# Expert rows turned by VectorE, their token numbers kept beside the sums, and blocks closed without GpSimd's drain

## The edit

The three blocks are opened with `no_gpsimd_drain=True`. The scattered row loses its extra columns and is written in another order of its columns; a slot's rows are loaded by four DMAs, each into 32 partitions, so that VectorE's transposition of squares of 32 by 32 gives the whole transposition, and TensorE then reads each half of it as 4 runs of 32 with gaps. TensorE's `turn_rows` and ScalarE's `keep_rows` are gone. The token's number travels in an extra column of the sums.

```diff
-        block = ctx.enter_context(nc.Block())
+        block = ctx.enter_context(nc.Block(no_gpsimd_drain=True))
...
# scale_rows, ScalarE
-            last = nc.scalar.activation(self.row[:, odd, t, :D], self.xf[:, t], ACT.Copy, scale=self.score[:, 1, t:t + 1])
+            last = nc.scalar.activation(self.row[:, odd, t].rearrange("p (a c j) -> p c a j", c=DC, j=SQUARE),
+                                        self.xf[:, t].rearrange("p (c a j) -> p c a j", c=DC, j=SQUARE),
+                                        ACT.Copy, scale=self.score[:, 1, t:t + 1])
...
# choose, VectorE
-        wait(dve, self.rows_scattered[odd], 16 * BT * batch)
-        nc.vector.tensor_copy(self.row[:, odd, :, D], self.token[:, odd]).then_inc(self.token_made, 1)
...
-        total = b.sb("total", [P, 2, BT, D])
+        total = b.sb("total", [P, 2, BT, RECORD])
-        rows = b.sb("rows_in", [P, ROW_RING, RECORD])
-        sums = b.sb("sums_in", [P, SUM_RING, D])
+        rows = b.sb("rows_in", [P, ROW_RING, D])
+        sums = b.sb("sums_in", [P, SUM_RING, RECORD])
...
# load_rows, SyncE
                 if j >= ROW_RING:
                     sp.wait_ge(rows_turned, j - ROW_RING + 1)
-                    sp.wait_ge(targets_made, j - ROW_RING + 1)
                 start = sp.value_load(source_i[0:1, j:j + 1], min_val=0, max_val=EXPERTS * REGION - P)
-                sp.dma_start(rows[:, j % ROW_RING], scratch["rows"][bass.ds(start, P)]).then_inc(
-                    rows_in[j % ROW_RING], 16)
+                squares = scratch["rows"][bass.ds(start, P)].rearrange("(b i) (a x) -> a i b x", i=SQUARE, x=DC * SQUARE)
+                for a in range(P // SQUARE):
+                    sp.dma_start(rows[a * SQUARE:(a + 1) * SQUARE, j % ROW_RING].rearrange(
+                        "i (b x) -> i b x", x=DC * SQUARE), squares[a]).then_inc(rows_in[j % ROW_RING], 16)
...
# TensorE
-            def turn_rows(j):
...
-                for c in range(DC):
-                    last = nc.tensor.transpose(front_ps[:, 0, c * P:(c + 1) * P],
-                                               rows[:, j % ROW_RING, c * P:(c + 1) * P], ident[:])
-                last.then_inc(rows_turned, 1)
+            def row_chunk(j, c):
+                return rows_t[:, j % 2].rearrange("p (b c i) -> p c b i", c=DC, i=SQUARE)[:, c]
...
-                                                rows_t[:, j % 2, c * P:(c + 1) * P],
+                                                row_chunk(j, c),
...
             for j in range(SLOTS):
                 expert_gate(j + 1)
-                turn_rows(j + 2)
                 expert_up(j + 1)
                 expert_down(j)
...
# ScalarE
-            def keep_rows(j):
...
-                nc.scalar.copy(rows_t[:, j % 2], front_ps[:, 0, :D]).then_inc(rows_t_kept, 1)
...
# VectorE
                 if t == 0:
                     wait(dve, sums_scattered[odd], 16 * BT * batch)
+                    nc.vector.tensor_scalar(total[:, odd, :, D], token[:, odd], -2.0 * BLOCK, None,
+                                            ALU.add).then_inc(token_used, 1)
...
+            def turn_rows(j):
+                if j >= SLOTS:
+                    return
+                dve.wait_ge(rows_in[j % ROW_RING], 16 * P // SQUARE * (j // ROW_RING + 1))
+                if j >= 2:
+                    dve.wait_ge(up_done, TILES + j - 1)
+                nc.vector.transpose(rows_t[:, j % 2], rows[:, j % ROW_RING]).then_inc(rows_turned, 1)
...
                 add_shared(i, 0, odd, batch)
+                if nxt is None:
+                    turn_rows(0)
                 add_shared(i, 1, odd, batch)
...
                 if nxt is None:
+                    turn_rows(1)
                     times_up(BLOCKS, 0)
...
                 nc.vector.tensor_copy(target_i[:, j % 2:j % 2 + 1],
-                                      rows[:, j % ROW_RING, D:D + 1]).then_inc(targets_made, 1)
+                                      sums[:, j % SUM_RING, D:D + 1]).then_inc(targets_made, 1)
...
             for j in range(SLOTS):
+                turn_rows(j + 2)
                 if j + 1 < SLOTS:
                     times_up(BLOCKS, j + 1)
```

More of the change, by code:

```diff
@@ L60 @@
 RECORD = D + 16
+SQUARE = 32
 def wait(eng, semaphore, value):
@@ L610, in __init__ @@
         self.xf_t = b.sb("xf_t", [P, 2, DC, BLOCK])
-        self.row = b.sb("row", [P, 2, BT, RECORD])
+        self.row = b.sb("row", [P, 2, BT, D])
         self.stats = b.sb("stats", [P, BT, 6])
@@ L650, in __init__ @@
         self.pool_step = b.sem("pool_step")
-        self.top_made, self.tanh_made, self.score_made, self.row_made, self.token_made = (
-            b.sem("top_made"), b.sem("tanh_made"), b.sem("score_made"), b.sem("row_made"), b.sem("token_made"))
+        self.top_made, self.tanh_made, self.score_made, self.row_made, self.token_used = (
+            b.sem("top_made"), b.sem("tanh_made"), b.sem("score_made"), b.sem("row_made"), b.sem("token_used"))
         self.rows_scattered = [b.sem("rows_scattered0"), b.sem("rows_scattered1")]
@@ L842, in find_place @@
         nc.vector.tensor_copy(self.place_i[:, odd], self.place[:]).then_inc(self.placed, 1)
-        dve.wait_ge(self.token_made, i + 1)
+        wait(dve, self.token_used, i - 1)
         self.link(dve, i, nc.vector.tensor_scalar(self.token[:, odd], self.token[:, odd], float(2 * BLOCK), None, ALU.add))
@@ L883, in fill_tails @@
             first = slice(e * REGION, e * REGION + P)
-            sp.dma_start(self.scratch["rows"][first], self.tail_row[:]).then_inc(self.row_tails_set, 16)
-            sp.dma_start(self.scratch["sums"][first], self.tail_row[:, :D]).then_inc(self.sum_tails_set, 16)
+            sp.dma_start(self.scratch["rows"][first], self.tail_row[:, :D]).then_inc(self.row_tails_set, 16)
+            sp.dma_start(self.scratch["sums"][first], self.tail_row[:]).then_inc(self.sum_tails_set, 16)
     def start_vector(self, dve):
@@ L1197, in feed @@
     xf_made, xf_t_kept, placed = f.xf_made, f.xf_t_kept, f.placed
-    row_made, token_made = f.row_made, f.token_made
+    row_made, token_used = f.row_made, f.token_used
     rows_scattered, sums_scattered, row = f.rows_scattered, f.sums_scattered, f.row
@@ L1238, in feed @@
         sums_in = [b.sem(f"sums_in{r}") for r in range(SUM_RING)]
-        rows_turned, rows_t_kept = b.sem("rows_turned"), b.sem("rows_t_kept")
+        rows_turned, total_zeroed = b.sem("rows_turned"), b.sem("total_zeroed")
         targets_made, slot_stats_made, slot_moments_made = (
@@ L1290, in load_sums @@
                     sp.wait_ge(added, TILES + j - SUM_RING + 1)
+                    sp.wait_ge(targets_made, j - SUM_RING + 1)
                 start = sp.value_load(source_i[0:1, j:j + 1], min_val=0, max_val=EXPERTS * REGION - P)
@@ L1355, in expert_gate @@
                     return
-                pe.wait_ge(rows_t_kept, j + 1)
+                pe.wait_ge(rows_turned, j + 1)
                 pe.wait_ge(silu_made, TILES + j - 1)
@@ L1411, in block_step @@
                     pe.wait_ge(keep["down_in"], 16 * EXPERTS)
-                    turn_rows(0)
                 front(f.turn_xf)
@@ L1415, in block_step @@
                 if nxt is None:
-                    turn_rows(1)
                     expert_gate(0)
@@ L1490, in block_step @@
                     copy_gate(0)
-                    keep_rows(0)
-                    keep_rows(1)
                     make_silu(BLOCKS, 0)
@@ L1513, in _ @@
                     make_silu(BLOCKS, j + 1)
-                keep_rows(j + 2)
                 copy_gate(j + 2)
@@ L1533, in add_shared @@
                     wait(dve, sums_scattered[odd], 16 * BT * batch)
-                nc.vector.scalar_tensor_tensor(total[:, odd, t], x1[:, odd, t], 2.0, block_down(i, t),
+                    nc.vector.tensor_scalar(total[:, odd, :, D], token[:, odd], -2.0 * BLOCK, None,
+                                            ALU.add).then_inc(token_used, 1)
+                nc.vector.scalar_tensor_tensor(total[:, odd, t, :D], x1[:, odd, t], 2.0, block_down(i, t),
                                                ALU.mult, ALU.add).then_inc(added, 1)
+            def turn_rows(j):
[5 more added lines that the diff above has]
+                nc.vector.transpose(rows_t[:, j % 2], rows[:, j % ROW_RING]).then_inc(rows_turned, 1)
             def copy_up(j):
@@ L1629, in add_sum @@
                     dve.wait_ge(out_stored[j % 2], 16 * (j // 2))
-                nc.vector.tensor_tensor(final[:, j % 2], slot_down(j), sums[:, j % SUM_RING],
+                nc.vector.tensor_tensor(final[:, j % 2], slot_down(j), sums[:, j % SUM_RING, :D],
                                         ALU.add).then_inc(added, 1)
                 nc.vector.tensor_copy(target_i[:, j % 2:j % 2 + 1],
-                                      rows[:, j % ROW_RING, D:D + 1]).then_inc(targets_made, 1)
+                                      sums[:, j % SUM_RING, D:D + 1]).then_inc(targets_made, 1)
                 dve.wait_ge(added, TILES + j + 1)
```

(9 more changed lines are left out.)

## The computation

```python
def reference(x, Wq, Wk, Wv, Wo, ln_w, ln_b, router_w, gate_w, up_w, down_w, sh_gate, sh_up, sh_down):
    # x [4, 1024, 256]; 16 heads of 16; 8 experts, gate_w and up_w [8, 256, 512], down_w [8, 512, 256]; all f32
    x = layernorm(x + causal_attention_with_rope(x, Wq, Wk, Wv) @ Wo.T)
    xf = (layernorm(x) * ln_w + ln_b).reshape(4096, 256)
    logits = xf @ router_w
    top_idx, top_score = argmax(logits, -1), sigmoid(max(logits, -1))
    routed = 0
    for e in range(8):                                # one expert per token
        w = where(top_idx == e, top_score, 0.0)[:, None]
        xe = xf * w
        routed += (silu(xe @ gate_w[e]) * (xe @ up_w[e])) @ down_w[e]
    shared = silu(xf @ sh_gate) * (xf @ sh_up) @ sh_down
    return layernorm(x + (x + routed + shared).reshape(x.shape))
```

## The kernel as it stood

| what | value |
|---|---|
| time, median of 3 runs | 1023.3 us (1023.15 to 1023.7) |
| the profiled execution: its own time, its span | 1023.55 us, 1021.7 us |
| mean granted TensorE clock | 0.982 of full speed |
| busy, share of the span | PE 96%, DVE 69%, ACT 47%, POOL 36% |
| L1361 and L1374, gate and up of the slots: busy TensorE | 76.0 and 76.1 us |
| L1349, the transposes of the slots: count, mean | 78, 273 ns |
| L706, the router's products, which read their tokens as 4 runs of 32 with gaps: median | 273 ns (272 for L1349 in the same view) |
| load of a slot's rows (136 KB), from issue to landing | 2.1 us |

### Profiler output for the unedited kernel

The page is one execution under the profiler, slowest core; times in us unless marked ns, Lnnn a source line. Parts: engine busy times, 40 slices in busy tenths (PEclk is TensorE's granted clock), DMA queues, the critical chain, the costliest instruction groups (busy, mean ns, idle before and its releaser), DMA issues. The chain is left out here.

```text
span 1021.7 us, 19098 instructions
## 1 busy us (share of the span) xinstructions
PE 983.3 (96%) x6302; PEld 587.8 (58%) x6302; DVE 703.3 (69%) x1741; ACT 475.7 (47%) x685; POOL 363.8 (36%) x483
## 2 busy tenths in 40 slices
PE   7998899999999999999999799999999999999993
PEld 4555343444434444344443366666666999999993
DVE  5887888888888888888884166666665445545442
ACT  2553267666676666766667422212222333333330
POOL 7994232222212222222213213444443234333342
PEclk9998799999999999999999899999999999999997
DMA  7798433345554564534700357222162222222220
GB/s 288 179 243 190 68 56 58 60 57 84 94 95 69 84 96 68 96 59 71 145 12 13 121 174 249 84 84 83 42 212 72 63 80 70 75 77 69 78 80 21
DMA packets 79819, 100.15 MB, mean 98 GB/s; under 512 B 28048, under 2 KB 66448, under 8 KB 76400
## 3 DMA queue, kind: packets, MB, share of 16 engines
q1 hardware_dynamic: 66208, 72.65, 34.2%
q10 hardware_dynamic: 8576, 12.58, 3.7%
q0 software_dynamic: 4944, 13.77, 3.5%
HBM read 65.86 MB, written 32.70 MB: 96 GB/s over the span
## 5 line engine op out<-in xcount | busy, mean ns | idle before, releaser
L1061 ACT ACTIVATE probs<-scores_ps 128x1024 f32<-128x1024 f32 (+3 forms) x384 | 290.5, 809 | 139.1 <-PE scores_ps L987 137.2
L301 DVE TENSOR_REDUCE maxima<-max_ps 128x1 f32<-128x512 f32 (+2 forms) x352 | 232.0, 687 | 39.2 <-PE max_ps L259 20.6
L259 PE MATMUL max_ps<-k_stack,q_stack 96*128 96x512 bf16 (+3 forms) x768 | 222.8, 333 | 1.9 <-DVE maxima L296 0.5
L1152 POOL TENSOR_SCALAR_AFFINE_SELECT probs<-probs 128x512 f32<-128x512 f32 x128 | 81.3, 635 | 323.6 <-ACT probs L1061 323.6
L987 PE MATMUL scores_ps<-q_stack,k_stack 99*128 99x512 bf16 (+3 forms) x768 | 183.0, 328 | 3.0 <-PEq L359 1.6
L1007 PE MATMUL out_ps<-probs,v_ones 128*32 128x512 f32 (+3 forms) x1536 | 164.1, 499 | 2.3 <-POOL probs L1152 1.8
L296 DVE CUSTOM_DVE_ANT_0 masked_out<-max_ps,mask_wide 128x384 bf16<-128x384 f32 (+1 forms) x256 | 151.5, 622 | 20.3 <-PE max_ps L259 17.7
L259 PEld LDWEIGHTS max_ps<-k_stack,q_stack 96*128 96x128 bf16 x768 | 74.7, 97 | 150.0 <-DVE maxima L296 55.6
L1448 ACT ACTIVATE silu<-gate_ps 128x512 f32<-128x512 f32 x71 | 42.4, 597 | 233.0 <-PE gate_ps L1361 135.7
L987 PEld LDWEIGHTS scores_ps<-q_stack,k_stack 99*128 99x128 bf16 x768 | 69.5, 99 | 52.8 <-ACT probs L1061 8.0
L1528 DVE TENSOR_TENSOR hidden_t<-silu,up_ps 128x512 f32<-128x512 f32 x39 | 26.8, 688 | 99.9 <-PE up_ps L1374 99.9
(11 more groups left out here) (170 smaller groups left out, 1260.8 us busy)
## 6 DMA issues: line engine op xcount, KB each, us to landing
k_stack<-k_parts SPq DMA_DIRECT2D x96, 128.0 KB, 4.5
q_stack<-q_parts SPq DMA_DIRECT2D x96, 128.0 KB, 7.4
q_parts<-parts SPq DMA_DIRECT2D x32, 192.0 KB, 3.2
k_parts<-parts SPq DMA_DIRECT2D x32, 192.0 KB, 3.2
rows_in<-expert_rows SPq DMA_DIRECT2D x39, 136.0 KB, 2.1
sums_in<-expert_sums SPq DMA_DIRECT2D x39, 128.0 KB, 2.0
x_t<-in_x_cols SPq DMA_DIRECT2D x8, 512.0 KB, 10.9
heads_rows<-heads_out SPq DMA_DIRECT2D x32, 128.0 KB, 1.9
```

Of the source, the lines that this page charges most:

```text
L259: last = nc.tensor.matmul(part, self.q_stack[:ROWS, u.slot, h0 + k, t * P:(t + 1) * P], self.k_stack[:ROWS, u.slot, h0 + k, chunk * BLOCK: ...
L301: nc.vector.tensor_reduce(self.maxima[:, u.slot, chunk, h0:h0 + heads, t], self.bank("piece", u.i, n)[:, :heads * keys].rearrange("p (h k) ...
L1061: nc.scalar.activation(probs[:, s % RING, 2 * pair:2 * pair + 2, n0:], scores_ps[:, pair, :, n0:], ACT.Exp).then_inc(exp_done, 1)
L1152: nc.gpsimd.affine_select(out=tile, in_=tile, compare_op=ALU.is_ge, fill=0.0, base=0, pattern=[[0, GROUP], [1, P]], channel_multiplier=-1) ...
```

## Forecast, written ahead of the run

The prediction took TensorE to set the pace in the 39 expert slots. From 1023.3 us it subtracted 8.6 for the transpositions and 5 for the last drain, giving about 1009.7 us, between 1006 and 1015.5.

## Timing with the edit

Faster: a run takes 1.6% less time than it did.

The changed kernel takes 1006.64 us (median of 4 runs, 1006.29 to 1006.89), against 1023.22 us before: a ratio of 0.9836, 95% interval 0.9824 to 0.9848.

The account below looks back on a forecast made before the run.

Parts of the forecast that it names:

- TensorE sets the pace of the slots, so what leaves its order leaves the time: 39 expert slots: taking two transpositions out of TensorE's order saves 0.22 us each, 8.6 us in all; slot 5.30 us.
- What is put in their place is hidden: Expert slots: VectorE's transposition, estimated at 0.63 us, fits its 2.62 us of idle time; reading runs of 32 costs nothing.
- The small loads do not come late: Expert slots: four small loads per slot are issued some two slots ahead of use, against 2.1 us for one load before.
- strongest way to a slower kernel: Expert slots: loads of 256-byte pieces take 8.4 us instead of 2.1, one slot waits for the next; about 1135 us.
- The inner drains count nothing: Two inner program ends: GpSimd was idle some us before the other engines were done, so removing its drain gains nothing.
- The drain at the last end: After the final scatter lands: 8.9 us hold drain and program closing; removing the drain gains 5 us, 0 to 8 possible.

## Afterwards

### Why the prediction was right, and which term of it was off

The main cause of the result is double: the drain at the end of the last program is gone (8.5 us), and two transpositions per slot no longer hold TensorE (8.2 us). 8.5 + 8.2 = 16.7, against 16.6 us measured between the medians, 1023.22 and 1006.64. The prediction had both mechanisms. Its time of 1009.7 us was 3.1 us too long, because it put the drain at 5 us. The uneven clock of the first program has no part in the 16.6 us as far as the two profiles show: they start the last program at 577.52 and 577.38 us.

**TensorE sets the pace of the slots, so what leaves its order leaves the time.** Right. The prediction took 0.22 us for a slot, from the start of the transpositions to that of up, times 39 slots, 8.6 us. The slot fell from 5.52 to 5.30 us, and the way from the first TensorE instruction of the last program to the last scatter from 432.77 to 424.61 us, 8.16 us less. With the transpositions put back on TensorE, of a tile that nobody reads, that way was 432.57 us again, and the slot 5.52 us. So TensorE's time is what was gained, not the copy on ScalarE behind it.

**What is put in their place is hidden.** Right, with a size on the safe side. VectorE's transposition was put at 0.63 us, twice the 317 ns of one of half the size that read PSUM, and took 0.45; it lies in time that VectorE spends waiting for up, which fell from 2.62 to 2.05 us per slot. With each slot turned twice, the slot stayed at 5.30 us. The Trainium skill, VectorE: DVE Perf Modes, section The three transpose paths, says that VectorE turns blocks of 32 by 32 and does not move them about. In this kernel the four loads put the blocks in place, and the trace shows one instruction of 447 ns doing the rest for a slot. TensorE's products that read runs of 32 with gaps have a mean of 275 ns, as before.

**The small loads do not come late.** Right, with more room than the prediction saw. It had the loads issued some two slots ahead of their use, and took as its strongest way to a slower kernel that they take four times as long, 8.4 us, and one slot waits for the next, about 1135 us. In the changed kernel's trace no engine waits for a row load. A slot's loads start 15.0 us, 2.8 slots, before VectorE turns the rows, against 5.8 us in the kernel before, so by this trace even a load of 8.4 us would have landed in time; loads that slow were not tried. The Trainium skill, DMA: Bandwidth & Descriptors, section Why small descriptors are slow (HBM only), says that pieces of 256 bytes carry a fixed cost each. Over the whole kernel the load queue moved the same 72.65 MB in 83,056 packets instead of 66,208; between 810 and 970 us, in the slots, its share of the DMA engines' time rose from 17.0 to 21.4%, with 8.39 MB moved instead of 7.84. The price is there, and off the path.

**The inner drains count nothing.** Right. With them in place TensorE waited 1.62 and 3.22 us for the start of the second and third program, without them 1.70 and 3.28 us.

**The drain at the last end was mis-sized.** The prediction counted 5 us, "with 0 to 8 possible", of the 8.9 us between the landing of the last scatter and the end of the span. It was 8.5 us, above even the 8 it held possible: with the drain off alone, in the kernel before, the stretch from the last scatter's start to the end of the span fell from 11.41 to 2.89 us. What is left of the 8.9 us for the closing of the program is 0.4 us. This term is more than the whole of the miss of 3.1 us: 3.5 us too little here, 0.4 us too much at the slots. With 8 us here the prediction's sum would have been 1006.7 us; the measured 1006.64 us lies in the range because its lower end, 1006 us, was put below that.

What stays open is how the 8.5 us are made up. They are not a fixed price: a second drain, in a fourth program of a single memset, added some 0.4 us with all that belongs to that program, and at the first inner end the next program began on GpSimd 5.2 us after its last instruction, drain included, and 5.3 us after it with no drain. The last program is the one that issues GpSimd's scatters, 103 in all; whether the cost grows with their number was not tried.

### What to carry to other kernels

Look at the end of the span: after the last DMA landing there can be a stretch in which no engine has an instruction, here 8.9 us, and a drain of the engine that issued the scatters can be most of it, here 8.5 us; it can be left out where the program itself waits until its scatters have landed, as this one does. Where one engine sets the pace and another waits in each round, a transposition moved from the first to the second can gain the whole time between the starts of two instructions, and the moved work may even be slower. Size such a move by starts (the 78 durations of 273 ns would have said 21.3 us, the starts said 8.6 us, and 8.2 us came), and then look at whether the new work ends before its reader comes: here a slot's turn ended 3.5 us before that slot's gate began (822.35 against 825.86 us), and VectorE still waited 2.05 us for up behind it.

### What the runs showed of the hardware

- GpSimd's drain at the end of a program that had issued scatters took 8.5 us, though all of them had been waited for (11.41 against 2.89 us from the last scatter's start to the end). A drain right behind it, in a further program, took 0.38 us at most, the memset included.
- Drains in front of programs whose start another engine held cost nothing that a trace shows (1.62 and 3.22 us of waiting with them, 1.70 and 3.28 us without).
- VectorE turned the squares of a 128 by 256 tile in f32 in 447 ns, and a second such instruction right behind the first took 404 ns, starting 0.37 us after it.
- TensorE's granted clock fell to its lower level, 1.2 GHz, between 81 and 90 us in six of the eight traces, and not in the other two, though TensorE had been partly idle just before in all of them (busy for 0.62 to 1.81 us from 78 to 81 us). In the six the second program started 1.8 to 3.8 us later than in the two.
- A slot's load in four DMAs held SyncE's queue 1.81 us instead of 0.33 us, and the first four slots' loads took 10.00 us to issue instead of 4.12 us. With 5.30 us per slot that leaves room; in a loop with shorter rounds the issuing would be the first thing to look at.
